# Global attention steps: masks added on VectorE, a projection ahead of the scores, q copied by VectorE, the residual added one step later

## What was changed

In the global steps the causal mask is no longer put into the score bank by matmuls. VectorE adds it while it reads the scores, in one operation per block that also gives the negated row maximum and writes the masked, negated scores to `Pr`; the exponentials then work in place in `Pr`. The score blocks are all computed over their full 128 columns. A third mask of zeros serves the block below the diagonal. The score bank is released by the maxima and not by the exponentials. The copies of q for units 1 to 3 move from ScalarE to VectorE. Projection 0 now stands before the first scores and the other projections are spread anew. The residual of a global sequence is added at the start of the next body. The order of all four lists changes with it.

```diff
@@ -259,7 +261,14 @@
         def lows(b, u):
 
             n = UNITS * b.n_a + u
-            return n + 1 if b.a.kind == "G" else 8 * n - 7 * UNITS * SEQS + 8
+            return 6 * n + 6 if b.a.kind == "G" else 8 * n - 2 * UNITS * SEQS + 8
+
+        def queries(b, u, a_qT, v_qT):
+
+            n = UNITS * b.n_a + u + 1
+            if b.a.kind == "L":
+                return a_qT, n + SEQS - UNITS * SEQS
+            return (a_qT, b.n_a + 1) if u == 0 else (v_qT, (UNITS - 1) * b.n_a + u)
 
         def bodies(eng, body):
@@ -472,7 +481,7 @@
                         pe.wait_ge(g_add, least(8 * n_before - left))
                     elif u % 2 == 0:
                         pe.wait_ge(g_rot, least(8 * (n_before - SEQS) - left))
-                    ps = take(f"T{kind}", read, n)
+                    ps = take(f"T{kind}", *(queries(b, u, a_qT, v_qT) if kind == 0 else (read, n)))
                     for a in range(2):
                         pair = 2 * u + a
@@ -485,12 +494,9 @@
                 n = UNITS * b.n_a + u
                 causal = b.a.kind == "G"
                 half = WINDOW
-                pe.wait_ge(a_qT, n + 1)
+                pe.wait_ge(*queries(b, u, a_qT, v_qT))
                 pe.wait_ge(v_kT, n + 1)
-                if causal or (isinstance(n, int) and n == UNITS * SEQS):
-                    pe.wait_ge(a_x, n)
...
@@ -500,23 +506,15 @@
 
                     k = kT[e * DH:(e + 1) * DH, u % 2, a, :]
                     to = S[c * half:(c + 1) * half, e, a * SEQ + t * P:a * SEQ + (t + 1) * P]
-                    if causal and t == 0 and c == 0:
-                        to, keys = to[:, 0:half], k[:, 0:half]
-                    elif t == 0:
+                    if t == 0:
                         keys = k[:, 0:P]
-                    elif c == 1:
+                    elif c == 1 or causal:
                         keys = k[:, P:SEQ]
-                    elif causal:
-                        to, keys = to[:, 0:half], k[:, P:P + half]
                     else:
                         keys = k[:, half:P + half].rearrange("p (s k) -> p s k", k=half)[:, ::-1, :]
-                    return mm(to, query(a, e, t, c), keys, start=not causal, stop=True, skip_group_check=True)
-
-                if causal:
-                    for e in range(2):
-                        mm(S[:, e, :], idb[:, :], mk[:, 0, None, :, :].to_broadcast((P, 2, TT, P)),
-                           start=True, stop=False, skip_group_check=True)
-                else:
+                    return mm(to, query(a, e, t, c), keys, start=True, stop=True, skip_group_check=True)
+
+                if not causal:
                     mm(S[:, 0, 0:half], idb[:, :], idb[:, 0:half], start=True, stop=True, skip_group_check=True)
                 if causal:
                     pe.wait_ge(v_res, b.n_a)
@@ -575,7 +573,7 @@
                     take("A2", v_res, b.n_a + 1)
                     pe.wait_ge(w_o, 16 * (layer + 1))
                     if b.a.kind == "G":
-                        pe.wait_ge(a_x, UNITS * (b.n_a + 1))
+                        pe.wait_ge(v_max, lows(b, UNITS - 1))
                 ps = banks["A2"]
                 for a in pairs:
@@ -659,38 +657,38 @@
             def global_step(b):
 
                 turn_qk(b, 0)
+                project(b, 0)
                 scores(b, 0)
                 turn_qk(b, 1)
                 if b.f:
                     ln_mean(b)
-                project(b, 0)
+                project(b, 1)
+                project(b, 2)
                 if b.f:
                     ln_var(b)
-                project(b, 1)
+                scores(b, 1)
                 if b.f:
                     ln_turn(b)
-                scores(b, 1)
                 turn_ps(b, 0)
+                project(b, 3)
                 if b.f:
                     ln_spread(b)
-                project(b, 2)
-                project(b, 3)
                 values(b, 0)
                 turn_qk(b, 2)
+                project(b, 4)
                 scores(b, 2)
                 turn_ps(b, 1)
-                project(b, 4)
                 project(b, 5)
                 values(b, 1)
                 turn_qk(b, 3)
+                project(b, 6)
                 scores(b, 3)
                 turn_ps(b, 2)
-                project(b, 6)
                 project(b, 7)
                 values(b, 2)
                 project(b, 8)
+                out_project(b, (0, 1, 2, 3))
                 project(b, 9)
-                out_project(b, (0, 1, 2, 3))
                 turn_ps(b, 3)
                 out_project(b, (4, 5))
@@ -887,24 +885,28 @@
 
                 n = UNITS * b.n_a + u
                 if b.a.kind == "G":
-                    act.wait_ge(pe_pt, least(part(b, u - 1, 0)))
-                    act.wait_ge(v_max, lows(b, u))
+                    for a in range(2):
+                        for e in range(2):
+                            i, x = 4 * e + 2 * a, Pr[:, u % 2, e, a, 0, :]
+                            act.wait_ge(v_max, lows(b, u) - 5 + 3 * a + e)
+                            f(x, x, ACT.Exp, bias=nm[:, u % 2, i:i + 1], scale=-1.0, accum_out=rs[:, u % 2, i:i + 1])
+                        act.wait_ge(v_max, lows(b, u) - 3 + 3 * a)
+                        for e in range(2):
+                            i, j = 4 * e + 2 * a + 1, 8 + 2 * e + a
+                            x, y = Pr[:, u % 2, e, a, 1, :], Pr[:, u % 2, e, a, 2, :]
+                            f(x, x, ACT.Exp, bias=nm[:, u % 2, i:i + 1], scale=-1.0, accum_out=rs[:, u % 2, i:i + 1])
+                            last = f(y, y, ACT.Exp, bias=nm[:, u % 2, i:i + 1], scale=-1.0,
+                                     accum_out=rs[:, u % 2, j:j + 1])
+                    last.then_inc(a_x, 1)
+                    return
                 for a in range(2):
                     for e in range(2):
                         for t in range(TT):
                             i = 4 * e + 2 * a + t
-                            if b.a.kind == "L":
-                                x = Pr[:, u % 2, e, a, t, :]
-                                act.wait_ge(v_max, lows(b, u) - 7 + 4 * a + 2 * e + t)
-                                last = f(x, x, ACT.Exp, bias=nm[:, u % 2, i:i + 1], scale=-1.0,
-                                         accum_out=rs[:, u % 2, i:i + 1])
-                                continue
-                            last = f(Pr[:, u % 2, e, a, t, :], S[:, e, a * SEQ + t * P:a * SEQ + (t + 1) * P], ACT.Exp,
-                                     bias=nm[:, u % 2, i:i + 1], accum_out=rs[:, u % 2, i:i + 1])
-                        if b.a.kind == "G":
-                            x = 8 + 2 * e + a
-                            last = f(Pr[:, u % 2, e, a, 2, :], S[:, 2, e * SEQ + a * P:e * SEQ + (a + 1) * P], ACT.Exp,
-                                     bias=nm[:, u % 2, i:i + 1], accum_out=rs[:, u % 2, x:x + 1])
+                            x = Pr[:, u % 2, e, a, t, :]
+                            act.wait_ge(v_max, lows(b, u) - 7 + 4 * a + 2 * e + t)
+                            last = f(x, x, ACT.Exp, bias=nm[:, u % 2, i:i + 1], scale=-1.0,
+                                     accum_out=rs[:, u % 2, i:i + 1])
                 last.then_inc(a_x, 1)
 
@@ -947,35 +949,32 @@
 
                 later = next_cuts(b)
                 start = isinstance(b.q.seq, int) and b.q.seq == 0
+                take_input(b)
                 evac_q(b, 0)
-                take_input(b)
+                evac_chunk(b, 0)
                 exps(b, 0)
-                evac_q(b, 1)
                 if b.f:
                     squares(b)
+                evac_chunk(b, 1)
                 if start:
                     cut_qkv(*later[0])
-                evac_chunk(b, 0)
-                evac_chunk(b, 1)
+                evac_chunk(b, 2)
                 evac_p(b, 0)
                 exps(b, 1)
-                evac_q(b, 2)
-                evac_chunk(b, 2)
                 evac_chunk(b, 3)
+                evac_chunk(b, 4)
                 if start:
                     cut_qkv(*later[1])
                 evac_p(b, 1)
                 for x in () if start else later[0:2]:
                     cut_qkv(*x)
                 exps(b, 2)
-                evac_chunk(b, 4)
                 evac_chunk(b, 5)
                 if start:
                     cut_qkv(*later[2])
-                evac_q(b, 3)
+                evac_chunk(b, 6)
                 evac_p(b, 2)
                 exps(b, 3)
-                evac_chunk(b, 6)
                 evac_chunk(b, 7)
                 evac_chunk(b, 8)
                 evac_chunk(b, 9)
@@ -1150,6 +1149,17 @@
                 dve.wait_ge(a_gelu, 3 * b.n_f)
                 copy(bG[:, None, :], par[:, ds(b.f.layer, 1), 10:10 + MT]).then_inc(v_bG, 1)
 
+            def evac_q(b, u):
+
+                n = UNITS * b.n_a + u
+                dve.wait_ge(pe_tq, n + 1)
+                dve.wait_ge(pe_s, n)
```

(118 more changed lines are left out.)

## The computation

```python
q = jnp.einsum('bsd,hdk->bshk', x, W_Q) + b_Q
k = jnp.einsum('bsd,hdk->bshk', x, W_K) + b_K
v = jnp.einsum('bsd,hdk->bshk', x, W_V) + b_V
sin, cos = _rope_sin_cos(S, ROTARY_DIM)
q = _apply_rotary(q, sin, cos)
k = _apply_rotary(k, sin, cos)
scores = jnp.einsum('bqhd,bkhd->bhqk', q, k) / ATTN_SCALE
causal = jnp.tril(jnp.ones((S, S), dtype=bool))
scores = jnp.where(causal[None, None], scores, -jnp.inf)
pattern = jax.nn.softmax(scores, axis=-1)
z = jnp.einsum('bhqk,bkhd->bqhd', pattern, v)
out = jnp.einsum('bqhd,hdm->bqm', z, W_O) + b_O
```

## Where the time went without the edit

| what | value |
|---|---|
| time, median of 3 runs | 3598.71 us (3593.77 to 3601.21) |
| the profiled execution | 3601.66 us, its span 3599.7 us |
| TensorE matmul busy | 3305.1 us (92%) |
| TensorE weight load busy | 2816.3 us (78%) |
| VectorE busy | 2586.4 us (72%) |
| ScalarE busy | 2180.3 us (61%) |
| GpSimd busy | 1761.4 us (49%) |

### One profiled run, no edit

How to read it: one execution, slowest core, us unless ns; L and a number is a source line. 1 busy time by engine, 2 the same in 40 slices (tenths; PEclk the granted TensorE clock), 3 DMA queues, 4 the chain that set the end, 5 groups by cost and what they waited for, 6 DMA issues and landing times.

```text
span 3599.7 us, 84161 instructions
## 1 busy us (share of the span) xinstructions
PE 3305.1 (92%) x28064; PEld 2816.3 (78%) x28064; DVE 2586.4 (72%) x7191; ACT 2180.3 (61%) x6607; POOL 1761.4 (49%) x1088
## 2 busy tenths in 40 slices
PE   3888888899999999999999999999999999999997
PEld 2666666688888888878888788888788887888886
DVE  6555455777777777777777877777777777777774
ACT  2555555665666665666666666656565656665653
POOL 6111113655555555565545555555564546655450
PEclk9999999999999999999999999999999999999999
DMA  4000001000010000001000100001000001000001
GB/s 108 4 4 3 6 15 31 31 2 0 0 40 13 25 1 0 18 24 36 1 0 0 41 29 9 0 0 30 23 25 1 0 0 40 29 9 0 0 0 48
DMA packets 45091, 58.36 MB, mean 16 GB/s; under 512 B 15632, under 2 KB 32012, under 8 KB 44696
## 3 DMA queue, kind: packets, MB, share of 16 engines
q1 hardware_dynamic: 43288, 50.78, 4.6%
q0 software_dynamic: 1536, 4.20, 0.4%
HBM read 50.77 MB, written 4.19 MB: 15 GB/s over the span
## 4 chain that ended last, share of the span: by engine, by line
PE 54%; ACT 20%; DVE 13%; issue 11%; ACTq 1%; DMA 0%; DVEq 0%; POOL 0%; POOLq 0%; SPq 0%
PE S L584 10%; PE A L459 6%; PE A L642 5%; PE A L461 5%; PE A L460 5%; ACT L921 3%; PE O L562 3%; DVE t L1218 3%; PE T L479 3%; ACT PT L916 3%; ACT Pr L899 3%; DVE qr L1214 2%; ACT Pr L902 2%; PE T L542 2%; PE S L630 2%
## 5 line engine op out<-in xcount | busy, mean ns | idle before, releaser
L1505 POOL TENSOR_TENSOR qr<-qr,t 128x512 f32<-128x512 f32 x448 | 593.8, 1326 | 1103.1 <-DVE t L1218 1103.1
L899 ACT ACTIVATE Pr<-Pr,nm 128x128 f32<-128x128 f32 x1536 | 594.6, 390 | 336.5 <-DVE nm L1172 336.5
L459 PE MATMUL A<-Wh,xsh 128*128 128x512 f32 x1344 | 579.4, 431 | 14.5 <-DVE xT L1305 12.8
L461 PE MATMUL A<-Wh,xsl 128*128 128x512 f32 x1344 | 533.6, 397 | 0.0
L460 PE MATMUL A<-Wl,xsh 128*128 128x512 f32 x1344 | 533.2, 397 | 0.0
L1514 POOL TENSOR_TENSOR rn<-ssq,minus_half 128x32 f32<-128x32 f32 x96 | 520.7, 5424 | 0.0
L1526 POOL TENSOR_TENSOR qr<-qr,rn 128x512 f32<-128x512 f32 x384 | 439.1, 1175 | 7.5
L584 PE MATMUL S<-OT,Wo 128*128 128x256 f32 x1792 | 415.3, 380 | 6.0 <-DVE G L1283 5.2
L916 ACT ACTIVATE PT<-T 128x512 f32<-128x512 f32 x480 | 261.7, 594 | 248.6 <-PE T L542 247.5
L1214 DVE TENSOR_TENSOR qr<-raw,tab 128x512 f32<-128x512 f32 x448 | 375.7, 839 | 13.1 <-ACT raw L845 12.6
L1196 DVE TENSOR_TENSOR Pr<-Pr,rr 128x512 f32<-128x512 f32 x448 | 373.9, 875 | 7.7
(11 more groups left out here) (147 smaller groups left out, 8019.6 us busy)
## 6 DMA issues: line engine op xcount, KB each, us to landing
Wraw<-in_l_wqkv SPq DMA_DIRECT2D x72, 256.0 KB, 2.9
W1raw<-in_l_w SPq DMA_DIRECT2D x6, 1364.0 KB, 5.8
Wo<-in_l_wo SPq DMA_DIRECT2D x6, 1024.0 KB, 5.6
W<-in_l_w SPq DMA_DIRECT2D x6, 640.0 KB
kept<-hT SPq DMA_DIRECT2D x8, 256.0 KB, 2.5
qr<-kept SPq DMA_DIRECT2D x1, 2048.0 KB, 7.8
tab<-in_tab_l SPq DMA_DIRECT2D x6, 256.0 KB, 3.2
Wraw<-in_wq SPq DMA_DIRECT2D x4, 256.0 KB, 5.9
```

Of the source, the lines that this page charges most:

```text
L459: mm(ps[:, :], xsh[:, k, toks], Wh[:, k, kind, cols], start=(k == 0 and b.q.kind == "L"), stop=False)
L461: last = mm(ps[:, :], xsl[:, k, toks], Wh[:, k, kind, cols], start=False, stop=(k == KD - 1))
L899: last = f(x, x, ACT.Exp, bias=nm[:, u % 2, i:i + 1], scale=-1.0, accum_out=rs[:, u % 2, i:i + 1])
L1505: p.tensor_tensor(chunk(slot), chunk(slot), t2[:, slot % 2, :], ALU.add).then_inc(g_add, 1)
```

## On the chip

The kernel now needs 1.6% less time.

| kernel | median, us | ratio to the kernel before, 95% interval |
|---|---|---|
| before (runs beside it) | 3599.96 | 1 |
| after | 3539.28 (3538.38 to 3543.05) | 0.9837 [0.9826, 0.9849] |

The change saves 60.7 us. The two profiled spans, 3599.7 and 3537.1 us, differ by 62.6 us. Of these, 58.1 lie in the eight global steps: from ScalarE's copy of the second global input to its copy of the second local input the kernel before takes 554.15 us (98.74 to 652.89) and the kernel after 496.09 us (97.96 to 594.05). The other 4.5 us lie outside these steps; the runs of the kernel before spread over 7.5 us by themselves, so no change of the local steps is shown by them.

A forecast was written before the change was run, and what follows sets the result against it. TensorE was taken to bound the global step: 55 us of work plus about 8.5 us of gaps, 63.5 us, 5 us less, eight times 40 us. Predicted 3,560 us, 8 times in 10 between 3,538 and 3,585.

The forecast's parts named there:

- the shorter waits of the scores: Global step, behind the cut heads: scores wait 1.74 and 1.03 us for q's copy, expected to shrink to a few tenths.
- TensorE bounds the step: Global step of 68.60 us: TensorE busy for 58.40, VectorE 37.74, ScalarE 36.31, with some 10 us of gaps.
- TensorE's work: Global step after the change: 55 us of TensorE work, to which about 8.5 us of gaps are added.
- The masks' share of it: Mask matmuls removed from TensorE in a global step: 0.60 us a pair, four pairs a step.
- The wait before the variance matmuls: TensorE's longest gap in a global step, 4.75 us, behind exponentials, q's copy and squares; to shrink to a few tenths.
- The waits that VectorE would make: New gaps in a global step: turned variance about 2 us, first values about 3 us, two scores some 0.6 us.
- VectorE was put at nearly 50 us a step: VectorE's busy time in a global step, 37.74 us before, rises near 50 us through masking and q copies.
- Twelve masking operations: VectorE, each of four units: twelve operations of 0.29 us replace the reductions, near 4 us, so 2 us more.
- The copies of q, put at 1.5 us each: Three q copies added to VectorE in a global step, about 1.5 us each.
- the sum was 63.5 us a step: Global step: 55 us of TensorE work plus about 8.5 us of gaps, 5 us less, eight times: 40 us.
- The clock's price: Around the long gap TensorE's granted clock is 0.86 over 12 us, which costs 1 to 2 us more.
- The way to slower: VectorE becomes the longest chain of each global step, stretching it to 70 us, giving 3,610 us; chance of slower 0.06.

## Afterwards

### Why the prediction was right, and which term was off

The main cause of the measured 60.7 us is the new order of TensorE's list in the global steps, above all the projections that stand between the transposes of q and k and their scores. With just two of them (4 and 6) put back behind the scores the kernel took 3591.6 us in place of 3539.3. With all lists in the old order, but masks and q on VectorE and the residual late, it took 3601.1 us, as long as before. The order works in two ways of about equal size: with those two put back, a step lost 3.6 us to longer waits of TensorE and 3.2 us because the same matmuls ran at a lower granted clock (0.95 in place of 1.00).

The prediction didn't name these two projections. It put the shorter waits of the scores down to q's copies leaving ScalarE and to one projection before the first scores. With q's copies on VectorE and nothing between transposes and scores, the scores of two units waited 1.58 and 2.01 us in the run with the two put back, and 2.01 us each with all lists in the old order; in the kernel before such waits were 1.03 to 1.74 us, and with a projection between them they are 0.38 us. On this point its mechanism was incomplete.

The parts don't add up one by one. The order alone, in the kernel before, took 3575.3 us, about 22 us less than the kernel before as it was. The other parts then make it work: putting q's copies back on ScalarE cost 25 us (3564.3), putting the masks back as matmuls 15 us (3554.5), putting one projection behind the variance matmuls 16 us (3555.0). Each figure is for that part with all others in place.

Point by point:

- That TensorE bounds the step, and that its waits stand behind ScalarE, held. Of the 7.1 us by which a steady step got shorter (68.6 to 61.5), 3.4 are waits (10.07 to 6.68) and 3.6 busy time (58.4 to 54.8).
- TensorE's work was forecast as 55 us a step and measured as 54.8. The masks' share of it was counted as 2.4 us a step; putting them back as matmuls, at the same granted clock of 1.00, added 1.9 us.
- The wait before the variance matmuls was to fall to a few tenths; it fell from 4.75 to 1.30 us. Squares still follow twelve exponentials.
- The waits that VectorE would make were forecast as about 2 us for the turned variance, about 3 for the first values and 0.6 twice before scores. They measured 0.51, 2.62 and 0.38 twice. The new waits were seen in the right places, the first of them four times too long. This is the term of the sum that was mis-sized: all waits of a step were put at 8.5 us and measured 6.68.
- VectorE was put at nearly 50 us a step and is at 44.4. Twelve masking operations were counted as near 4 us from rows of 0.29 us each, 2 us a unit more than before. All of a unit takes 3.05 us, since they start 0.21 us apart. The Trainium skill, "Vector Engine (DVE) Microarchitecture Reference", section 5.2, gives 1.0417 ns a column and about 75 ns for each instruction; for 128 columns that is an estimate of 208 ns, and the trace's 0.21 us agrees. Putting the masks back as matmuls took 3.2 us a step off VectorE, so they had cost 0.8 us a unit. The copies of q, put at 1.5 us each, cost 1.2: with them back on ScalarE VectorE was busy 3.7 us less. That the turned variance waited so briefly because VectorE had less to do than forecast is likely, but was not tried by itself.
- So the sum was 63.5 us a step, 5 us less, where 61.5 was measured, 7.1 us less. Eight times 5 made 40 us; the eight steps gave 58. The time of 3539.3 us lies 20.7 us below the point forecast, a third of the gain, and only 1.3 us inside the range of 3538 to 3585; that it fell inside is in part luck.
- The clock's price was put at 1 to 2 us a step, because the granted clock was 0.86 around the long wait. It did rise to 1.00, and about 1.7 us a step are left for it once the 1.9 us of the masks are taken from the busy time. That a change of order can cost as much through the clock as through the waits themselves (3.2 and 3.6 us a step) was not in the prediction.
- The way to slower, VectorE as the longest chain, did not come: it is busy for 44.4 of 61.5 us.

That the masks had to leave TensorE is not shown as a large gain: with the clock at 1.00 the step with mask matmuls takes 62.0 us, 0.5 us more than without. Most of the 15 us that they cost over the whole kernel lies in steps at a lower clock: of six steps read, the three at 0.97 took 8.3 us more than the same steps after the change, the three at 1.00 together 1.4 us. The late residual was not tried alone; with the residual at the step's end and the new order, TensorE waited 0.82 us before the first projection, and after the change it does not.

### What to carry to other kernels

Where a result must be copied by another engine before TensorE can use it, put independent matmuls between the two, as long as the copy takes, before moving the copy to a faster or idler engine: moving it without that, together with the masks and the residual, gave nothing here (3601.1 us). Read TensorE's waits and its busy time apart after every change of order: here the same 466 matmuls of a step took 54.8 us at a granted clock of 1.00 and 58.0 at 0.95, so that moving two projections cost nearly as much by the clock as by waits. And take the cost of short operations in a row from start to start, not from the length of a row.

### What the runs showed of the hardware

TensorE's clock has two levels, 1.2 and 2.4 GHz, and the granted clock of a stretch is their mixture. In the kernel before, two stretches behind the 4.75 us wait (stages), and matmuls of 512 columns of a projection in each of them (timeline):

```profile
313.27:318.50 5.23, 5.23 (x19) 4.15 (x20) 2.17 (x7) 1.04 (x2) 0.38 (x1) 0.67 0.00 0
318.50:331.00 12.50, 10.63 (x105) 8.44 (x104) 10.16 (x17) 8.19 (x32) 3.00 (x3) 1.00 0.00 0
```

```profile
315.31 0.63 PE L459 MATMUL A<-Wh,xsh 128*128 128x512 f32 x1
315.73 0.63 PE L460 MATMUL A<-Wl,xsh 128*128 128x512 f32 x1
...
322.49 0.39 PE L459 MATMUL A<-Wh,xsh 128*128 128x512 f32 x1
322.72 0.40 PE L460 MATMUL A<-Wl,xsh 128*128 128x512 f32 x1
```

They start 0.42 us apart in the first stretch, which fits the lower level, and 0.23 us apart in the second, at the upper. The Trainium skill, "TensorE: Matmul & The Clock Gate", under "Wait — 56ns, not 53.3ns?", gives 426.7 and 215.7 ns for 512 columns at the two levels. The trace's 0.42 us agrees with the first; its 0.23 us is a little longer than the second.

Not expected was how loosely a wait and the fall of the clock hang together. With one projection behind the variance matmuls, a wait of 2.94 us in one step left the clock at 1.00, and a wait of 2.92 us in the same place two steps later went with 0.95 and 2.8 us more. With projections 4 and 6 moved, matmuls slowed down about 0.9 us after the end of the 2.62 us wait before the first values; after the change the same wait, with the same list ahead of it in the step, had no such effect. With mask matmuls, neighbouring steps of one program were at 0.97 and 1.00. What decides it is left open. Neither the sum of a step's waits nor the longest of them sets the clock: the kernel before, with 10.07 us of waits and one of 4.75, had 0.98 in a step; with q's copies on ScalarE, 7.32 us and at most 2.58 went with 0.95; with mask matmuls, 5.3 us and at most 1.88 went with 0.97 in one step and 1.00 in the next. All six steps read of the kernel after, with 6.68 us of waits in the one summed, had 1.00.
